# Routing the tokens of a mixture of experts: the slot table in two parts, a centred gate, a ring of 32 fetches, and filler products on TensorE

## The edit

Nine things are changed.
- Stage G: `gate_turn_early` stands ahead of `scores(g + 1)`, in another PSUM bank (7, not 4), and the odd `turn_p` waits for its copy. `gate_centred` on DVE adds the column sums, times -1/256, to the gate itself, so the logits are made from a centred gate, and `mcs` is gone.
- The tiles are numbered alternating over the batches (`tile_of`).
- The choice is made in two parts: `choose(SOON)` for eight tiles when their logits stand, `choose(LATE)` for six. Both read PSUM.
- The last `weigh_sum` moves ahead of the choice; the rank products move ahead of the last `weigh_v`, `turn_p` and `weigh_v`; the last `project` moves ahead of the table (and into bank 7).
- One exponent of the route moves from the table's start into the slot loop, where it shares the table load with that of the last two tiles, now at slot 18, not 30. The weights' arithmetic moves to slots 24 and up.
- While the slot table is made, PE runs one product without use for each tile, identity by 256 columns, and four of 512 columns after (`keep_busy`).
- The ring holds 32 fetches, in groups of 1, 1, 1, 2, 3, 4, 5, 7, 8, 8, ....
- In front of the loop, `gate_up(0)` and `squash(0)` stand ahead of the second fetch's turn.
- SP stores the normed rows after all 14 are there, and the output by batches.

```diff
+                if L == "G" and k % 2 and 0 <= k // 2 + 1 - TURN_AT < B * EARLY_TURNS:
+                    pe.wait_ge(s("on_ready"), turned_early(k // 2 + 1 - TURN_AT) + done(L, "on_ready"))
...
+                if L == "G" and 0 <= g - TURN_AT < B * EARLY_TURNS:
+                    gate_turn_early(pe, g - TURN_AT)
                 if g + 1 < NG16:
                     scores(g + 1)
-                if L == "G" and 0 <= g - TURN_AT < 2 * EARLY_TURNS:
-                    gate_turn_early(pe, g - TURN_AT)
...
+                if L == "G" and g == TURN_AT + 2:
+                    gate_centred(dve)
...
-        tile_of = lambda i: i // TB * HT + i % TB
+        tile_of = lambda i: i % B * HT + i // B
...
-        NFS, NBB, RING = 4, 8, 16
+        NFS, NBB, RING = 4, 8, 32
...
-        FETCH_AT = (0, 1, *range(3, NJT, 4), NJT)
+        FETCH_AT = (0, 1, 2, 3, 5, 8, 12, 17, *range(24, NJT, 8), NJT)
...
-        EARLY_BANK, GATE_BANKS = 4, (0, 1, 2)
+        EARLY_BANK, GATE_BANKS = 7, (0, 1, 2)
...
-        TURN7_AT, LOGITS7_AT, CHOOSE7_AT, EXP7_AT, WEIGH7_AT = 2, 4, 22, 30, 34
+        TURN7_AT, LOGITS7_AT, CHOOSE7_AT, EXP7_AT, WEIGH7_AT, WEIGH_AT = 2, 4, 8, 18, 22, 24
...
+        def gate_centred(dve):
+            dve.wait_ge(sem("on_ready"), turned_early(0) + done("G", "on_ready"))
+            gate = pk["H"]["gate"].rearrange("p (c e) -> p c e", c=DC)
+            nc.vector.tensor_tensor(gate, gate, MW["colsum"].rearrange("p (o e) -> p o e", o=1).to_broadcast([P, DC, NE]),
+                                    ALU.add).then_inc(sem("H_step"), 1)
...
                              stop=True).then_inc(sem("H_table_ps"), 1)
+            weigh_v(2 * NG16 - 2)
+            turn_p(2 * NG16 - 1, HT)
             weigh_v(2 * NG16 - 1)
+            project(NG16 - 1)
...
+                nc.tensor.matmul(ps[:, 4, 0:D], ident, pk["const"]["slots"][:, 0:D], start=True, stop=True)
+            keep_busy(4, 4)
...
             turn_rows(0)
             at = {0: expert(0)}
+            gate_up(0, at[0])
             turn_rows(1)
-            gate_up(0, at[0])
...
+            for i in range(4, 6):
+                normed(i)
             take_pT(2 * NG16 - 2)
-            for i in range(4, 8):
+            for i in range(6, NS):
                 normed(i)
             take_o(2 * NG16 - 2)
-            for i in range(8, NS):
-                normed(i)
             take_pT(2 * NG16 - 1)
             take_o(2 * NG16 - 1)
-            act.wait_ge(sem("H_step"), 3)
-            nc.scalar.activation(MW["pr"], MW["pr"], ACT.Exp)
...
                 if j == EXP7_AT:
-                    act.wait_ge(sem("H_step"), 9)
+                    act.wait_ge(sem("H_step"), 10)
+                    nc.scalar.activation(MW["pr"], MW["pr"], ACT.Exp)
                     nc.scalar.activation(MW["dpr"], MW["dpr"], ACT.Exp).then_inc(sem("p_ready"), 1)
...
+            weigh_sum(2 * NG16 - 1)
             norm_std_dve(dve, "H0", SPARSE)
...
+            def choose(part):
+                raw = LOGITS[part.start]
+                for t in range(part.start, part.stop):
+                    loose(ve.max(MW["top"][:, t, :], raw[:, t, :]))
...
+                link(ve.tensor_tensor(MSEL[:, part], gt[:, part], eq[:, part], ALU.add))
+
             dve.wait_ge(sem("H_table_ps"), 1)
...
+            choose(SOON)
+            dve.wait_ge(sem("H_table_ps"), 2)
+            choose(LATE)
...
-                if j >= 4:
-                    weights(j - 4)
+                if j == 4:
+                    weights(0)
+                if j >= WEIGH_AT:
+                    weights(j - WEIGH_AT + 1)
```

More of the change, by code:

```diff
@@ L258, in build @@
         Y_REG = ps[:, 5, 0:D]
+        y_reg = lambda L, g: ps[:, 7, 0:D] if L == "G" and g == NG16 - 1 else Y_REG
         PT_REG = ps[:, PT_BANK:PT_BANK + 2, :].rearrange("p k n -> p (k n)")
@@ L494, in heads16_pe @@
                 gate_turn(pe, 5)
-                pe.wait_ge(sem("H_in"), LOADS["H"])
+                gate_turn(pe, 6)
+                pe.wait_ge(sem("H_step"), 1)
                 for m in range(EARLY_TURNS):
-                    gate_logits(pe, m)
-                gate_turn(pe, 6)
+                    mm = gate_logits(pe, m)
+                mm.then_inc(sem("H_table_ps"), 1)
+                for m in range(EARLY_TURNS, TB):
+                    mm = gate_logits(pe, m)
+                mm.then_inc(sem("H_table_ps"), 1)
                 weigh_v(2 * NG16 - 3)
-                gate_logits(pe, 4)
-                gate_logits(pe, 5)
-                gate_logits(pe, 6).then_inc(sem("H_table_ps"), 1)
                 turn_p(2 * NG16 - 2, HT)
                 project(NG16 - 2)
-                weigh_v(2 * NG16 - 2)
-                turn_p(2 * NG16 - 1, HT)
-                return weigh_v, project
+                return weigh_v, turn_p, project
         def heads16_act(act, L):
@@ L2885, in gate_copy_early @@
             if i == 0:
-                nc.scalar.copy(MW["colsum"], COLSUM)
+                nc.scalar.activation(MW["colsum"], COLSUM, ACT.Copy, scale=-1.0 / D)
             nc.scalar.copy(XT_ALL[:, n, :].rearrange("p (c n) -> p c n", c=DC)[:, :, b * P:(b + 1) * P],
@@ L3103, in moe_act @@
             take_rows(0)
+            squash(0)
             take_rows(1)
-            squash(0)
             for j in range(NJT):
@@ L3147, in moe_dve @@
-            link(ve.tensor_tensor(eq, pr, fourth, ALU.is_equal))
-            loose(ve.tensor_reduce(c16[:, 2, :], gt, AX.X, ALU.add))
-            flat = lambda v: v.rearrange("p t e -> p (t e)")
-            dve.wait_ge(sem("H_const"), 1)
-            link(ve.tensor_tensor_scan(flat(cum), flat(HK["start"]), flat(eq), 0.0, ALU.mult, ALU.add))
-            link(ve.tensor_tensor(cum, cum, per_t(c16[:, 2, :]), ALU.add))
-            link(ve.scalar_tensor_tensor(out=eq, in0=cum, scalar=float(TOP), in1=eq, op0=ALU.is_le, op1=ALU.mult))
@@ L3412, in store @@
             def store(first, n):
-                t = tile_of(first)
-                sp.wait_ge(sem("x_new"), first + n + done("H", "x_new"))
-                sp.dma_start(out_v[:, t:t + n, :], x[:, t:t + n, :]).then_inc(sem("out_done"), 16)
-            for first, n in ((0, 2), (2, 2), (4, 3), (7, 2), (9, 2)):
-                store(first, n)
+                for b in range(B):
+                    sp.wait_ge(sem("x_new"), B * (first + n - 1) + b + 1 + done("H", "x_new"))
+                    t = first + b * HT
+                    sp.dma_start(out_v[:, t:t + n, :], x[:, t:t + n, :]).then_inc(sem("out_done"), 16)
+            store(0, 2)
+            store(2, 2)
+            store(4, 1)
             sp.wait_ge(sem("H_last_y"), B * NE)
```

103 lines of the change are left out of this document (54 added, 49 removed).

## What the kernel has to compute

```python
logits = jnp.einsum('th,eh->te', x, gate_w)          # x is layer-normed
probs = jax.nn.softmax(logits, axis=-1)
topk_w, topk_idx = jax.lax.top_k(probs, 4)
topk_w = topk_w / jnp.sum(topk_w, axis=-1, keepdims=True)
one_hot = (topk_idx[..., None] == jnp.arange(N_EXPERTS)).astype(topk_w.dtype)
scores = jnp.einsum('tk,tke->te', topk_w, one_hot)
g = jnp.einsum('th,ehi->tei', x, w1)                 # i is 128 wide, h 256
u = jnp.einsum('th,ehi->tei', x, w3)
act = jax.nn.silu(g) * u
expert_out = jnp.einsum('tei,eih->teh', act, w2)
out = jnp.einsum('teh,te->th', expert_out, scores)
```

## The kernel as it stood

| | us |
|---|---|
| median of three runs | 1158.74 |
| lowest and highest | 1157.05, 1162.85 |
| the profiled execution | 1162.29 |
| its span | 1160.5 |
| PE, DVE, ACT, POOL busy | 1045.6, 762.9, 546.9, 444.5 |

### Profiler output for the unedited kernel

How to read it: one execution, slowest core, us unless ns; L and a number is a source line. 1 busy time by engine, 2 the same in 40 slices (tenths; PEclk the granted TensorE clock), 3 DMA queues, 4 the chain that set the end, 5 groups by cost and what they waited for, 6 DMA issues and landing times.

```text
span 1160.5 us, 20413 instructions
## 1 busy us (share of the span) xinstructions
PE 1045.6 (90%) x7461; PEld 793.8 (68%) x7461; DVE 762.9 (66%) x2069; ACT 546.9 (47%) x1359; POOL 444.5 (38%) x420
## 2 busy tenths in 40 slices
PE   6789799998798999899999989999998885999997
PEld 5566588887346764676666778788766663788785
DVE  5999943337887967883746666445688876343367
ACT  3677433334536744673534331233276665465521
POOL 0489843310434420454000000000078842755775
PEclk9899899999799999999999989999999985999999
DMA  9500145510020000001000090000022202555854
GB/s 294 240 1 3 23 130 158 160 53 1 1 73 1 2 1 19 2 5 52 1 1 1 4 316 33 1 1 1 1 89 89 89 23 70 159 164 150 179 168 126
DMA packets 57929, 83.63 MB, mean 72 GB/s; under 512 B 21203, under 2 KB 49485, under 8 KB 55149
## 3 DMA queue, kind: packets, MB, share of 16 engines
q1 hardware_dynamic: 51165, 64.17, 17.1%
q0 software_dynamic: 6672, 18.23, 6.2%
HBM read 56.93 MB, written 25.44 MB: 71 GB/s over the span
## 4 chain that ended last, share of the span: by engine, by line
PE 53%; DVE 20%; issue 15%; POOL 6%; ACT 4%; DMA 1%; SPq 0%; DVEq 0%; POOLq 0%
PE ps L1573 5%; PE ps L940 5%; PE ps L953 5%; PE ps L2961 4%; PE ps L2313 4%; PE ps L2977 2%; DVE work L743 2%; PE ps L2324 2%; PE ps L3004 2%; PE ps L2391 1%; PE ps L2343 1%; PE ps L2357 1%; PE ps L417 1%; POOL work L2256 1%; PE ps L1334 1%
## 5 line engine op out<-in xcount | busy, mean ns | idle before, releaser
L2256 POOL TENSOR_TENSOR work<-work 128x512 f32<-128x512 f32 x64 | 65.4, 1042 | 122.1 <-DVE work L2054 122.1
L637 POOL TENSOR_TENSOR work<-work 128x624 f32<-128x624 f32 (+1 forms) x64 | 78.4, 1225 | 56.4 <-DVE work L744 55.5
L3372 POOL DMA_INDIRECT dpack<-hall_rows,tile_idx x71 | 67.7, 953 | 54.8 <-PE ps L2953 18.7
L2961 PE MATMUL ps<-big,work 128*128 x284 | 75.2, 388 | 0.5 <-ACT work L3084 0.5
L2197 ACT ACTIVATE work<-ps,work 128x256 f32<-128x256 f32 x128 | 59.0, 476 | 26.6 <-DVE work L2049 26.6
L3225 DVE TENSOR_TENSOR work<-work,ps 128x128 f32<-128x128 f32 x71 | 20.5, 288 | 74.2 <-ACT work L3088 74.1
L417 PE MATMUL ps<-pack_const,work 128*128 128x128 f32 (+2 forms) x320 | 50.3, 290 | 17.3 <-POOL work L637 12.7
L544 ACT COPY work<-ps 128x640 f32<-128x640 f32 x64 | 44.3, 692 | 44.2 <-PE ps L417 43.7
L1573 PE MATMUL ps<-work,pack_F 128*128 128x256 f32 x288 | 63.4, 379 | 0.7 <-ACT work L1635 0.7
L304 POOL TENSOR_TENSOR hall<-hall,mask_add 128x1232 f32<-128x1232 f32 x16 | 41.6, 2620 | 56.3 <-DMA hall<-in_fside 56.3
L1573 PEld LDWEIGHTS ps<-work,pack_F 128*128 128x128 f32 x288 | 54.4, 190 | 8.1 <-ACT work L1635 0.9
(11 more groups left out here) (576 smaller groups left out, 2817.3 us busy)
## 6 DMA issues: line engine op xcount, KB each, us to landing
masked_bias<-hall SPq DMA_DIRECT2D x8, 1232.0 KB, 5.2
dpack<-masked_bias SPq DMA_DIRECT2D x8, 1232.0 KB, 6.4
expert_rows<-work SPq DMA_DIRECT2D x35, 256.0 KB, 2.8
hall<-in_fside SPq DMA_DIRECT2D x8, 616.0 KB, 7.4
dpack<-in_pack_D SPq DMA_DIRECT2D x1, 4115.0 KB, 17.0
big<-in_w SPq DMA_DIRECT2D x4, 1024.0 KB, 11.4
big<-in_pack_B SPq DMA_DIRECT2D x1, 2052.0 KB, 11.0
pack_F<-in_pack_F SPq DMA_DIRECT2D x1, 2052.0 KB, 24.0
```

Source lines behind the costliest of these rows:

```text
L637: gp.tensor_tensor(p, p, A["rs"][:, k % 2, :].rearrange("p (h o) -> p h o", o=1).to_broadcast([P, HPC, SK[L]]), ALU.mult).then_inc(s("pn_r ...
L2256: nc.gpsimd.tensor_tensor(LW["p"][:, u, heads, :], LW["p"][:, u, heads, :], LW["rs"][:, u, heads].rearrange("p (h o) -> p h o", o=1).to_br ...
L2961: mm = nc.tensor.matmul(ps[:, GU_B[j % 2], 0:2 * INTER], MW["xT"][:, j % 2, c * P:(c + 1) * P], big[:, bass.ds(at + c * 2 * INTER, 2 * INT ...
L3372: gp.indirect_dma_start(out=fetched(j), out_offset=None, in_=hall_rows[:, :], in_offset=bass.IndirectOffsetOnAxis(ap=tile_idx[:, j:j + 1], ...
```

## Expected

Five stages, five bounds: an engine-to-engine chain in stage G, DVE in the route, PE in slot loop and dense part. Terms -3.3 + 0.2 - 3.7 - 2.5 - 1.8 + 0.4 = -10.7; from median 1158.7, 1148.0, range 1142 to 1156.

## Timing with the edit

New time over old: 0.9894, so faster.

| | before | after |
|---|---|---|
| median, us | 1158.74 | 1147.28 |
| lowest and highest | 1157.05, 1162.85 | 1145.63, 1148.11 |
| the profiled execution | 1162.29 | 1146.76 |
| its span | 1160.5 | 1144.9 |

The ratio is 0.9894, with a 95% interval of 0.9866 to 0.9923. The forecast was 1148.0, range 1142 to 1156.

What follows compares the result with a forecast made beforehand.

Steps and rivals of the forecast that it cites:

- the filler's rival: Slot table: clock stays low throughout, filler on PE becomes the bound, +0.5 in all, 1159.2; chance 0.11.
- Stage G, -3.3 and +0.2: Stage G: transposes ahead of the scores save 0.55 in each of six early turns, 3.3; `gate_centred` on DVE costs 0.2.
- a sign of being wrong: Stage G: the prediction would be wrong if ACT's copies hold `turn_p`; no size given.
- Route, 6 sooner: Route: reordering on DVE and PE brings the table's start to 960.9, 6 us sooner.
- The collision on `nm`: Route: DVE makes `nm` while POOL's share runs and is locked out, adding 1.0.
- Table: Slot table: PE with filler becomes the pace; `tile_idx` stands at 973.0, against 976.69, -3.7.
- I let it rise at 965: Slot table: PE, busy from about 960, gets its high clock at 965; low till then is 2.4 tiles.
- The rival of the high clock from the start: Slot table: clock high from the table's start, 1.8 more gain, 1146.2; chance 0.10.
- Head, -2.5: Slot loop's head: row 3's turn waits for fewer fetches in its group, -2.5, bounds 2.0 to 3.0.
- two fetches fewer to wait for is 2 x 1.28: Loop's head: row 3's group shrinks from rows 3 to 6 to rows 3 and 4, each fetch 1.28.
- Return, -1.8: Slot loop at slot 58: the ring of 32 starts returns sooner and removes the wait, -1.8, bounds 0 to 1.8.
- Exponent, +0.4: Slot loop at slot 18: the exponent moved from the route joins ACT's stall, where PE waits, +0.4.

Runs made afterwards that it cites:

- e6: Changed kernel with stage G's early gate transposes behind the scores again, with the old bank and wait; ratio to the kernel before 0.9924.
- e7: Changed kernel with the small DVE operation `nm` moved behind the eight maxima of the first part of the choice; ratio to the kernel before 0.9874.
- e3: Changed kernel without the four 512-column products after the table, the fourteen of 256 columns kept; ratio to the kernel before 0.9886.
- e9: Kernel before with only the new fetch groups (1, 1, 1, 2, 3, 4, 5, 7, 8, ...) and the ring of 32; ratio to the kernel before 0.9964.
- e1: Changed kernel without any product without use, neither the fourteen of 256 columns nor the four of 512; ratio to the kernel before 0.9869.
- e12: Changed kernel without any product without use and with `nm` behind the first eight maxima; ratio to the kernel before 0.9865.
- e5: Changed kernel with fetch groups 1, 1, 1, 2, 3, 4, then groups of 4, at most 16 rows ahead of PE; ratio to the kernel before 0.9914.
- e4: Changed kernel with the old fetch groups 1, 2, 4, 4, ..., so the ring is 16 rows deep again; ratio to the kernel before 0.9952.
- e11: Kernel before with only the filler added: a 256-column product per table tile and four of 512 after; ratio to the kernel before 1.0057.
- e8: Changed kernel with the fourteen table products at 128 columns instead of 256, the four wide ones kept; ratio to the kernel before 0.9880.
- e2: Changed kernel without the fourteen 256-column products in the table, the four of 512 columns kept; ratio to the kernel before 0.9873.

## Review

### Why the prediction held, and where it did not

The sum was -10.7; the marks say -12.2, and the medians -11.5. The stated range had slips of its own: its two named ends (5.4 in stage G, 5.5 in the table) give 1144.1, not 1142, and halfway to the filler's rival is 1153.6, not 1156. The measured 1147.28 lies inside either way.

- *Stage G, -3.3 and +0.2:* -4.15, of which e6 gives back 4.13. Mechanism right, mis-sized: a pair of steps is 1.2 shorter (13.40 to 12.18), where 2 x 0.55 was forecast, but the last two turns, where I said that DVE sets the pace, gained too, and `gate_centred` cost nothing. `turn_p` does wait for ACT's copies, once in two steps. The forecast named that as a sign of being wrong, and it came without costing the gain.
- *Route, 6 sooner:* 6.5. The collision on `nm` cost its 1.0 (1.19 against 0.17), as the lock of two SBUF inputs on DVE against GpSimd has it (the Trainium skill, SBUF — State Buffer, Who interferes with whom); e7 shows the other side, an operation from PSUM that isn't held.
- *Table:* the path from `mean` to the cast is 4.1 shorter, forecast 3.7; the difference is the route's. PE at 0.75 for a tile is the pace, as said (0.70). The step that failed is "I let it rise at 965", which is 4.1 into the table of the forecast (960.9): the clock rose 1.0 into it (953.9, table from 952.9), before the first filler product. The rival of the high clock from the start had the mechanism. Yet the table took 12.3 to the cast's end, as forecast (12.1), and not that rival's 10.3, because PE began 1.0 into the table and not 0.6, its thirteen tiles took 10.1 and not 9.1, and the cast ended 1.1 behind the last tile's start and not 0.6. So the value was near by luck, for errors that cancel. In e3, where the clock rose 4.4 into the table, it took 13.3.
- *Head, -2.5:* -2.4 by the ninth `gate_up`, and row 3 at 8.9 after the end of the cast to a tenth. Yet the step "two fetches fewer to wait for is 2 x 1.28" is wrong as a cause: alone in the kernel before it gives 0.74 (e9). The groups only take the landing off the path; what is late next is PE at 1.2 GHz. The filler's clock gives 0.7 more (e1; 0.4 in e12). The rest, 0.9, is left for the swap of `gate_up(0)`, which I counted at nothing, and for a clock that rose 8.5 after the cast in e1 and 11.4 in e9; the two were not tried apart. The profile before had shown it, in the clock of 0.50 up to 988.
- *Return, -1.8:* right in the kernel before (e9: the stall is gone), but its bound was too narrow for the changed one, where it is 2.6 (e5) or more (e4). *Exponent, +0.4:* +0.3.
- *The filler's rival:* did not happen, since the clock was up 1.0 into the table. The nearest to it is e11, in the kernel before: low clock over half of the table, +6.4 by the marks.

What stays open: why the first return takes 11.2 us from issue to its add in e4 and 9.1 before, with the same groups; and what sets the moments of the clock. It rose in the changed kernel 19.0 after `mean`, in e3, whose program is the same up to there, 22.4 after, and in e1, where only the filler is missing, not in the table at all. In the six versions of the changed kernel with the filler of 256 columns it rose between 0.8 and 4.4 into the table, so the forecast's 4.1 is a value that occurs; in e8 it was up before the table and fell inside it.

### What to carry to other kernels

Products without use pay only on a TensorE that nobody waits for: here they cost 2.1 in the table to give 0.4 to 0.7 at the head. When a wait is taken away, price what is late next at the clock that PE will have there, and try the edit in both kernels: the same line of groups was worth 2.6 in one and 7 to 10 in the other. An operation with two SBUF inputs belongs behind one that reads PSUM, when a POOL operation is due; here that was worth 0.8. And before a difference is put down to an edit, look at the clock in the same rows: the 1.7 of e5 and the 0.9 of e8 were the clock's.

### What was not expected of the hardware

The clock falls while PE is full. Over the gate's products of 16 columns in the changed kernel:

```profile
933.60:939.60 6.00, 6.00 (x58) 6.00 (x56) 5.59 (x17) 4.25 (x7) 3.12 (x4) 1.00 0.00 0
939.60:946.60 7.00, 6.30 (x40) 4.94 (x39) 6.49 (x33) 5.68 (x12) 0.53 (x1) 0.55 0.01 2
```

When it falls is different from one execution to the next, and that moves the route. In e8 it fell some 2.5 us after `mean`, and the second part of the choice waited for its logits, which it does not in the changed kernel, where it fell 5.3 after:

```profile
943.50 0.59 DVE L3160 MAX8 work<-ps 128x8 f32<-128x16 f32 x6 [1.71 <-PE ps L2929]
```

That is 1.1 to 1.5 us of route (19.09 in e2, 19.48 in e8, 17.98 otherwise) that no edit of the two touches. At the exponent's stall it fell in e5 alone, behind waits of 0.78 and 0.70 that left it at 1.00 in the changed kernel. Distances to which the clock adds nothing repeat closely: stage G's is 92.34 to 92.39 in ten executions of ten programs, and 96.52 to 96.54 in four.
